# Seventh product added onto a running sum in alternating up banks; weights' low parts and mixing on VectorE

**Profiler page.** The page is one execution under the profiler, slowest core; times in us unless marked ns, Lnnn a source line. Parts: engine busy times, 40 slices in busy tenths (PEclk is TensorE's granted clock), DMA queues, the critical chain, the costliest instruction groups (busy, mean ns, idle before and its releaser), DMA issues.

```text
span 433.7 us, 5857 instructions
## 1 busy us (share of the span) xinstructions
PE 399.8 (92%) x1725; PEld 317.9 (73%) x1725; DVE 341.2 (79%) x473; ACT 266.8 (62%) x471; POOL 271.6 (63%) x241
## 2 busy tenths in 40 slices
PE   6989798888888899899899998999999999999996
PEld 3767586667776677678687876787888788888874
DVE  2888879899998998987988888768767865676764
ACT  2666454666656656567566757665667666767554
POOL 2798579978887798867875554435633653376100
PEclk9999899999999999999999999999999999999999
DMA  6921122221331213112112111111211113120002
GB/s 163 375 70 48 36 82 71 68 85 38 97 95 52 85 38 97 36 38 73 37 39 73 36 41 49 59 37 39 71 38 38 36 51 109 61 62 25 14 0 97
DMA packets 19647, 28.83 MB, mean 66 GB/s; under 512 B 2464, under 2 KB 8992, under 8 KB 19616
## 3 DMA queue, kind: packets, MB, share of 16 engines
q1 hardware_dynamic: 19120, 27.93, 20.8%
q10 hardware_dynamic: 432, 0.53, 0.4%
q0 software_dynamic: 64, 0.00, 0.3%
HBM read 26.36 MB, written 2.10 MB: 66 GB/s over the span
## 4 chain that ended last, share of the span: by engine, by line
PE 41%; DVE 33%; issue 9%; ACT 8%; SPq 3%; POOL 2%; DMA 2%; ACTq 0%; DVEq 0%; POOLq 0%
DVE hidden L629 10%; PE gate L796 5%; DVE h_low L634 4%; PE gate L798 4%; PE gate L797 4%; PE acc L796 4%; PE acc L797 4%; PE acc L798 4%; DVE up L640 4%; DVE r L665 3%; PE up L796 3%; DVE dn_low L611 3%; PE up L798 3%; ACT t L478 3%; PE up L797 3%
## 5 line engine op out<-in xcount | busy, mean ns | idle before, releaser
L354 POOL TENSOR_TENSOR gu_low<-gu_raw,gu_high 128x896 fp32r<-128x896 f32 x46 | 98.7, 2146 | 115.4 <-ACT gu_high L429 115.2
L634 DVE TENSOR_TENSOR h_low<-hidden,h_high 128x512 fp32r<-128x512 f32 x96 | 92.1, 960 | 40.5 <-ACT h_high L450 39.9
L450 ACT CAST h_high<-hidden 128x512 fp32r<-128x512 f32 x96 | 59.7, 622 | 95.3 <-DVE hidden L629 95.0
L444 ACT ACTIVATE gelu<-gate 128x512 f32<-128x512 f32 x96 | 57.6, 600 | 41.4 <-PE gate L798 41.4
L796 PE MATMUL gate<-xb_high,gu_high 128*128 128x512 f32 x192 | 75.8, 395 | 5.0 <-DVE xb_low L594 2.6
L796 PE MATMUL acc<-h_high,dn_high 128*128 128x512 f32 x192 | 75.8, 395 | 1.1 <-DVE h_low L634 1.1
L797 PE MATMUL acc<-h_high,dn_low 128*128 128x512 f32 x192 | 75.3, 392 | 0.0
L797 PE MATMUL gate<-xb_high,gu_low 128*128 128x512 f32 x192 | 75.2, 392 | 0.0
L798 PE MATMUL gate<-xb_low,gu_high 128*128 128x512 f32 x192 | 75.2, 392 | 0.0
L798 PE MATMUL acc<-h_low,dn_high 128*128 128x512 f32 x192 | 75.2, 391 | 0.0
L796 PE MATMUL up<-xb_high,gu_high 128*128 128x512 f32 x96 | 40.7, 424 | 22.1 <-DVE up L640 21.7
(11 more groups left out here) (123 smaller groups left out, 723.7 us busy)
## 6 DMA issues: line engine op xcount, KB each, us to landing
gu_raw<-w_gate_up SPq DMA_DIRECT2D x48, 256.0 KB, 2.7
dn_raw<-w_down SPq DMA_DIRECT2D x48, 128.0 KB, 2.0
g<-mix SPq DMA_DIRECT2D x16, 256.0 KB, 3.4
outT<-y SPq DMA_DIRECT2D x8, 256.0 KB, 2.2
x<-xT SPq DMA_DIRECT2D x2, 512.0 KB, 7.6
x<-xT ACTq DMA_DIRECT2D x2, 256.0 KB, 6.6
x<-xT SPq DMA_DIRECT2D x2, 256.0 KB, 6.8
m<-mask SPq DMA_DIRECT2D x2, 256.0 KB, 5.8
```

The source lines that it names most:

```text
L354: pool.tensor_tensor(gu_low[:, s, 1:8, :], gu_raw[:, s, 1:8, :], gu_high[:, s, 1:8, :].bitcast(F32), ALU.subtract).then_inc(gul_done, 1)
L444: act.activation(gelu[:, t, :], (bank_x, bank_z)[t][:], ACT.Gelu_apprx_tanh).then_inc(gelu_done[t], 1)
L450: act.copy(h_high[:, c % 2, t, :], hidden[:, t, :]).then_inc(hh_done[t], 1)
L634: dve.tensor_tensor(h_low[:, c % 2, t, :], hidden[:, t, :], h_high[:, c % 2, t, :].bitcast(F32), ALU.subtract).then_inc(hl_done[t], 1)
```

**Old kernel.**

- time, median of 3 (lowest, highest): 435.36 us (435.12, 435.92)
- the profiled execution: 435.55 us
- its span in the profile: 433.7 us
- TensorE (PE) busy: 399.8 us, 92%
- VectorE (DVE) busy: 341.2 us, 79%
- GpSimd (POOL) busy: 271.6 us, 63%
- ScalarE (ACT) busy: 266.8 us, 62%
- mean granted TensorE clock: 0.996

**Computes.**

```python
# L0: mixture of experts, top 2 of 8 by batch element, and a shared expert
h  = gelu(x @ gate) * (x @ up) * weight        # inner width 1024
x  = x + sum_of_three_jobs(h @ down)
# L1: base weight and the experts' low-rank terms, weighted by cond
x  = x + x @ W_base.T + b_base + 2.0 * lora(x, cond)
# L2, L3: eight masked weights (256 x 256), mixed by cond for each batch element
x  = x + x @ (sum_g cond[b, g] * weight[g] * mask).T + bias
...
```

**Modification.** The seed copy goes into one of two up banks that alternate from chunk to chunk. The second, the seventh and the fourth product are added onto it one after the other in that bank; `t0` is copied out after the second, and `c22` is formed from the bank after the seventh and from `p5`, ScalarE's copy of the fifth product. So VectorE's sum `up<-up,t` is gone and two sums per chunk stay; `hidden` of the first token half is written into the up bank instead of SBUF. TensorE's order within a chunk is new, with one of the four down products put off by a chunk. GpSimd keeps only the weights' sums (and a little work at the start), each held back until a low part of `hidden` is done. VectorE takes over `gu_low` (896 columns a chunk), the sums of `x`, both mixtures (one term a chunk in chunks 3 to 34), the mask and the identity. The folds of L1 to L3 move to chunks 28 to 46, into the up bank that is free, and both masks and all mixing weights come from one array each.

```diff
...
+        def free_bank(c):
+            return bank_y[(c + 1) % 2]
...
             def gate_up_sums(c):
                 s = c % WS
                 pool.wait_ge(gu_in[s], 16 * (c // WS + 1))
+                if c >= PLAIN + 2:
+                    pool.wait_ge(hl_done[1], c - PLAIN - 1)
                 step(pool.tensor_tensor(gu_raw[:, s, E1:E3 + 1, :], gu_raw[:, s, U1:G0 + 1, :],
                                         gu_raw[:, s, U0:U0 + 1, :].to_broadcast([P, 2, P]), ALU.subtract))
                 step(pool.tensor_tensor(gu_raw[:, s, E2, :], gu_raw[:, s, E1, :], gu_raw[:, s, G0, :], ALU.add))
                 pool.tensor_tensor(gu_raw[:, s, E4, :], gu_raw[:, s, G1, :], gu_raw[:, s, E2, :], ALU.subtract
                                    ).then_inc(gusum_done, 1)
-
...
-            def gate_up_low(c):
-                s = c % WS
-                pool.wait_ge(guh_done, c + 1)
-                if c == PLAIN:
-                    pool.wait_ge(gul_done, PLAIN)
-                pool.tensor_tensor(gu_low[:, s, 1:8, :], gu_raw[:, s, 1:8, :], gu_high[:, s, 1:8, :].bitcast(F32),
-                                   ALU.subtract).then_inc(gul_done, 1)
-
...
             def seed_y(c):
                 act.wait_ge(p1_done, fast(c))
                 if c == PLAIN:
...
                     act.wait_ge(final_out, FINAL_AT.index(c - 1) + 1)
-                act.copy(bank_y[:], bank_x[:]).then_inc(seed_done, 1)
-
-            def take_p7(c):
-                act.wait_ge(p7_done, fast(c))
-                if c > PLAIN:
-                    act.wait_ge(c22_done, fast(c) - 1)
...
+                act.copy(bank_y[c % 2][:], bank_x[:]).then_inc(seed_done, 1)
 
             def take_t0(c):
                 act.wait_ge(p6_done, fast(c))
                 if c > PLAIN:
                     act.wait_ge(z_seeded, fast(c) - 1)
-                    act.wait_ge(w_seeded, fast(c) - 1)
-                act.copy(t0[:], bank_y[:]).then_inc(t0_out, 1)
+                act.copy(t0[:], bank_y[c % 2][:]).then_inc(t0_out, 1)
+
+            def take_p5(c):
+                act.wait_ge(p5_done, fast(c))
+                if c > PLAIN:
+                    act.wait_ge(c22_done, fast(c) - 1)
+                act.copy(p5[:], bank_z[:]).then_inc(p5_out, 1)
 
...
+            def x_sum(b, n):
+                if n == 0:
+                    ins = dve.scalar_tensor_tensor(x_sums[:, 0, :], xblock(b, 1, 1), -1.0, xblock(b, 0, 1), ALU.mult,
+                                                   ALU.subtract)
+                elif n == 1:
+                    ins = dve.tensor_tensor(x_sums[:, 1, :], xblock(b, 0, 0), xblock(b, 0, 1), ALU.subtract)
+                else:
+                    dve.wait_ge(sum_done, 4 * b + n)
+                    ins = dve.tensor_tensor(x_sums[:, n, :], xblock(b, 1, 3 - n), x_sums[:, n - 1, :], ALU.subtract)
+                ins.then_inc(sum_done, 1)
 
             def gate_up_low(c):
+                s, first, last = c % WS, (0 if c < PLAIN else 1), (4 if c < PLAIN else 8)
                 dve.wait_ge(guh_done, c + 1)
-                dve.tensor_tensor(gu_low[:, c, 0:4, :], gu_raw[:, c, 0:4, :], gu_high[:, c, 0:4, :].bitcast(F32),
-                                  ALU.subtract).then_inc(gul_done, 1)
+                dve.tensor_tensor(gu_low[:, s, first:last, :], gu_raw[:, s, first:last, :],
+                                  gu_high[:, s, first:last, :].bitcast(F32), ALU.subtract).then_inc(gul_done, 1)
 
...
             def hidden_step(c, t):
+                b, j = c // CHUNKS, c % CHUNKS // CPE
+                by = 1.0 if j == 0 else top_w[:, b, j - 1:j]
+                up = out = bank_y[c % 2]
                 dve.wait_ge(gelu_done[t], c + 1)
                 if t == 0:
                     dve.wait_ge(up0_done, c + 1)
-                    up = bank_w
-                elif c < PLAIN:
-                    dve.wait_ge(up1_done, c + 1)
-                    up = bank_y
                 else:
-                    dve.wait_ge(c22_done, fast(c))
-                    up = c22
-                if c:
-                    dve.wait_ge(hl_done[t], c)
-                b, j = c // CHUNKS, c % CHUNKS // CPE
-                by = 1.0 if j == 0 else top_w[:, b, j - 1:j]
-                dve.scalar_tensor_tensor(hidden[:, t, :], gelu[:, t, :], by, up[:], ALU.mult, ALU.mult
-                                         ).then_inc(hid_done[t], 1)
+                    out = hidden1
+                    if c < PLAIN:
+                        dve.wait_ge(up1_done, c + 1)
+                        up = free_bank(c)
+                    else:
+                        dve.wait_ge(c22_done, fast(c))
+                        up = c22
+                    if c:
+                        dve.wait_ge(hl_done[1], c)
+                dve.scalar_tensor_tensor(out[:], gelu[:, t, :], by, up[:], ALU.mult, ALU.mult).then_inc(hid_done[t], 1)
 
...
             def recombine(c):
                 dve.wait_ge(t0_out, fast(c))
-                dve.wait_ge(p7_out, fast(c))
-                dve.tensor_tensor(bank_w[:], bank_w[:], t0[:], ALU.add).then_inc(w_seeded, 1)
-                dve.wait_ge(p5_done, fast(c))
+                dve.wait_ge(p5_out, fast(c))
                 dve.tensor_tensor(bank_z[:], bank_z[:], t0[:], ALU.add).then_inc(z_seeded, 1)
-                dve.wait_ge(z_seeded, fast(c))
-                dve.tensor_tensor(c22[:], bank_z[:], p7[:], ALU.add).then_inc(c22_done, 1)
-
...
+            def mix_term(n):
+                q, b = n // BATCHES, n % BATCHES
+                layer, group = q // GROUPS, q % GROUPS
+                dst = mixed[:, layer, b, :]
+                dve.wait_ge(g_in[q % GS], 16 * (q // GS + 1))
+                by = logits[:, b, group:group + 1]
+                if group == 0:
+                    dve.tensor_scalar(dst, g[:, q % GS, :], by, None, ALU.mult).then_inc(mix_done, 1)
                     return
-                dve.wait_ge(mix3_used, BATCHES * q)
-                dve.scalar_tensor_tensor(dst, g3[:, q % GS, :], logits[:, b, q:q + 1], dst, ALU.mult, ALU.add
-                                         ).then_inc(mix3_used, 1)
+                dve.wait_ge(mix_done, n - 1)
+                dve.scalar_tensor_tensor(dst, g[:, q % GS, :], by, dst, ALU.mult, ALU.add).then_inc(mix_done, 1)
+
...
-                if c > 0:
+                if 0 < c <= PLAIN:
+                    hidden_step(c - 1, 0)
+                    down_low(c - 1)
+                    hidden_low(c - 1, 0)
                     hidden_step(c - 1, 1)
                     hidden_low(c - 1, 1)
-                if c == 1:
-                    for n in (1, 2, 3):
-                        split_sum(0, n)
+                if c > PLAIN:
+                    hidden_step(c - 1, 1)
+                    hidden_step(c - 1, 0)
+                    down_low(c - 1)
+                    hidden_low(c - 1, 1)
+                if c == CHUNKS + 1:
+                    x1(0, 0, 1)
+                if 0 <= c - MIX_FROM < BATCHES * TERMS:
+                    mix_term(c - MIX_FROM)
+                if c > PLAIN:
+                    hidden_low(c - 1, 0)
                 if c >= PLAIN:
                     recombine(c)
-                hidden_step(c, 0)
-                down_low(c)
                 if c == 0:
-                    split_sum(0, 0)
-                if c == CHUNKS:
-                    x1(0, 0)
-                hidden_low(c, 0)
-                if c == CHUNKS:
-                    x1(0, 1)
+                    for n in range(4):
+                        split_sum(0, n)
+                if c + 2 < ALL:
+                    gate_up_low(c + 2)
                 if c == PLAIN + 1:
                     router_weights()
...
             for c in range(PLAIN, ALL):
+                up = bank_y[c % 2]
                 gate_up_ready(c)
                 pe.wait_ge(gelu_done[0], c)
-                if c == BIAS_AT + 1:
-                    pe.wait_ge(bias_done, BATCHES)
                 product_of(bank_x, G0, R1, c, True, False).then_inc(p1_done, 1)
+                down(c - 2, 0, (1,))
                 if c in (PLAIN, CHUNKS):
                     pe.wait_ge(xbl_done, 8 if c == PLAIN else 15)
-                pe.wait_ge(hid_done[0], c)
-                product_of(bank_w, E3, R7, c, True, False).then_inc(p7_done, 1)
+                pe.wait_ge(seed_done, fast(c))
+                product_of(up, E2, R6, c, False, False).then_inc(p6_done, 1)
                 pe.wait_ge(gelu_done[1], c)
                 product_of(bank_z, E1, R5, c, True, False).then_inc(p5_done, 1)
-                pe.wait_ge(seed_done, fast(c))
-                product_of(bank_y, E2, R6, c, False, True).then_inc(p6_done, 1)
-                down(c - 1, 0)
                 product_of(bank_x, G1, R2, c, False, True).then_inc(gate_done[0], 1)
-                pe.wait_ge(w_seeded, fast(c))
-                product_of(bank_w, U1, R4, c, False, True).then_inc(up0_done, 1)
+                pe.wait_ge(t0_out, fast(c))
```

(229 more changed lines are left out.)

161 lines of the change are left out of this document (51 added, 110 removed).

**After the run.** Slower: a run takes 1.6% more time than it did.

The kernel became slower: 441.90 us in the median of four runs (440.61 to 445.57), against 435.64 us for the kernel before, timed beside it (also four runs). The ratio is 1.0157, with a 95% interval of 1.0094 to 1.022, so it is slower by about one to two per cent. The execution profiled took 440.61 us and its span is 438.8 us.

A forecast was written before the change was run, and what follows sets the result against it. TensorE was taken to wait on VectorE, slowed beside GpSimd, in the first two thirds. Gains of 23 and some 3 us, less about 2 us at the start, took 435.4 to 411 us, range 402 to 423 us.

The forecast's parts named there:

- The first step that failed: In the chunk loop, VectorE stays under the 7.4 us of a chunk's 33 matmuls, so TensorE runs nearly without gaps.
- The second: TensorE's new order in a chunk: at least two other products stand between each product and the sum needing it.
- The third, a size: At the start, sums of x moved to VectorE give back about 2 us of the gain.
- The relief of VectorE: Beside an idle GpSimd, VectorE speeds up: 896 columns of low part in about 1 us, not 2.16 us.
- the way in which the forecast saw it end slower: VectorE stays slowed, costing 0.85 us in some 30 chunks, 25 us: 460 us in all; slower had chance 0.06.
- the 26 us: Chunk-loop gain: 23 us from 32 to 230 us, and some 3 us from the stretch after it.

**Why the prediction was wrong.**

The forecast was 411 us (402 to 423), with 92% on faster; the kernel took 441.9 us, 1.6% more than before.

**The main cause.** The change turned VectorE's loop by one step: the low part of a chunk's down weights (`dn_low`) is now made one step later, in the same step in which the mixed term that needs the load is due. SyncE issues its loads in the order of its program, and the load of the mixing weights stands behind one that waits for that low part. It was thus issued in the chunk that uses it: `dn_low` ended at 140.31 us, the load was issued at 140.90 and VectorE could use its data at 143.87, while VectorE stood idle for 2.75 us and TensorE then for 1.08 us. With this load alone moved one chunk earlier the kernel took 420.85 us, 21.0 us less than the change and 3.5% less than the kernel before. The Trainium skill, "DMA: Bandwidth & Descriptors", section "Anatomy of one DMA — SWDGE (gpsimd) path", says that DMA engines do not wait on semaphores and that any such wait takes place on the issuing sequencer before dispatch; the trace agrees: SyncE issued the down weights 0.21 us after `dn_low` had ended, and the mixing weights 0.38 us behind them.

**The first step that failed: that TensorE would run nearly without gaps, because VectorE would stay under the 7.4 us that a chunk's 33 matmuls take.** It went by compute only. VectorE did have the time (busy for 38.7 us of 50), and TensorE's wait of 21.7 us for the removed sum did vanish, but the list of what VectorE needs in time was not gone through: for each load, after which wait it is issued and in which step of its user's loop it is needed. Both could be read from the program. Waits for loads thus stood at nothing in the sum, without a reason. VectorE's wait for the mixing weights was nil before and 37.5 us, in 14 places, after.

**The second: that the new order "puts at least two other products between each product and the sum that needs it".** That is untrue of the copy of the first product into the up bank, which has one down product to hide behind. The copy starts when the product is out and takes 0.57 us; TensorE lost about 0.25 us in each chunk, and a chunk without a load wait took 7.75 us instead of 7.48. With two products there (and still two ahead of the seventh, where no gap was) the time fell from 420.85 to 412.01 us.

**The third, a size: "about 2 us go back for sums of x on VectorE at the start."** The sum `c` of chunk 2 began 4.1 us later (37.0 instead of 32.9 us). The order weighed more than the sums: VectorE made four splits and a low part of 896 columns ahead of the `hidden` that TensorE waited 6.5 us for, and the 12 matmuls after that wait started mostly 0.43 us apart, nearly twice the usual 0.23, at the lower of the two granted clock levels (1.2 instead of 2.4 GHz; the granted clock from 23.7 to 28.9 us was 0.50). With `hidden` put first there, the time fell by 2.95 us and chunk 2's `c` began at 33.7 us, 0.8 us later than before the change. The kernel before had such a stretch too, later: behind its longest wait for the removed sum, 2.8 us, nine matmuls started 0.43 us apart (granted clock 0.66 from 50 to 55 us). The end also grew, from 16.1 to 18.3 us after the last `c`. There TensorE waits 1.80 us for the last chunk's `h_low`, where two such waits of 0.33 and 0.43 us stood before; no run tried to mend it, so that cause is not shown.

**What held.** The relief of VectorE was as forecast. Its low part of 896 columns took 1.09 us (estimated: about 1 us), where GpSimd had taken 2.15 us; `h_low` with all operands in SBUF went from 0.96 to 0.71 us in the mean, while a sum with one operand in PSUM, `gate<-gate,t`, stayed at 0.689 us. Its busy time in the window from 80 to 130 us fell from 46.3 to 38.7 us of 50. The Trainium skill, "GPSIMD Engine Reference", section "1. Specifications", lists GpSimd's SBUF interfaces as shared with VectorE, with contention for VectorE instructions that have two SBUF inputs; the two rows agree with it. So the way in which the forecast saw it end slower, a VectorE that stays as slowed as before and needs 0.85 us more in some 30 chunks, did not come about either: the kernel was slower for another reason.

**What that leaves of the sum.** With the load, the order of products and the start mended, the kernel took 409.39 us, beside the 411 us forecast: the 26 us were there in the chunk loop (355.9 instead of 384.7 us for 45 chunks, a gain of 28.8 us), but the change as written handed them back through a late load, a short cover and a slow start. That the two times lie so close is in part luck, for the terms differ: the loop gave more than forecast, the start took 0.5 instead of 2 us, and the end took 2.1 us that the forecast did not have. The forecast named the source of the gain rightly and had no term for new waits; 8% on "not faster" was far too little for a change that reorders four engines at once.

**What to carry to other kernels.**

When a loop is turned by a step, go through every load and ask after which wait its issuing engine reaches it, and in which step of its user it is due; a buffer that is free in good time does not help where the issue sits behind another wait. When an awaited result goes, list the waits that could end last in its place (copy, load, first step) and price each before the gain is counted. A copy between two products wants cover of more than its own length: 0.57 us of copy behind 0.68 us of products (three matmuls of 0.23 us) still cost 0.25 us a chunk. In one chunk the copy began 0.20 us after the first of the three matmuls that were to cover it had started (131.54 and 131.34 us), so not all of the 0.68 us was cover.

**What the runs showed of the hardware.**

A load of 256 KB, 2.9 us in the median from issue to landing, cost 21.0 us through 14 late issues, while the DMA engines were busy for a share of only 0.21 (80 to 130 us); its wait sat in VectorE's program ahead of work that TensorE needed. After TensorE's gap of 6.5 us at the start, 12 matmuls took 5.27 us instead of 2.72 (at 0.227 us each), 2.55 us more on top of the gap, at a granted clock of 0.50.
